# Merging the weight loads, splitting M bank by bank, and preparing key tiles 16 to 23 in unit 4 of an eight-core attention kernel

**Profile.** One profiled execution on the slowest core, in us unless ns is written; L12 is line 12 of the kernel. 1 busy time (PEld: TensorE's weight loads), 2 busy tenths in 40 slices (PEclk: granted clock), 3 DMA queues, 4 the chain that ended last, 5 costly groups with the idle time before them and its releaser, 6 DMA issues.

```text
span 241.7 us, 3127 instructions; the slowest of 8 cores (237.4 to 241.7 us)
## 1 busy us (share of the span) xinstructions
PE 223.2 (92%) x1042; PEld 105.5 (44%) x1042; DVE 155.4 (64%) x326; ACT 105.4 (44%) x181; POOL 53.8 (22%) x128
## 2 busy tenths in 40 slices
PE   6999999999988799999692999999999999889993
PEld 5212274844433344444240444444444444345672
DVE  0087298769999229959891568585294966662633
ACT  2419675278379004094953183292816404050000
POOL 1036100220350000768465230653000000000000
PEclk9999999999999999999798899999999999999998
DMA  3998989999999984789999829549665446413201
GB/s 106 191 366 300 177 230 244 190 298 328 186 220 203 183 216 132 100 152 120 208 223 198 176 47 217 92 140 185 106 106 141 104 87 174 87 29 58 83 37 56
DMA packets 73951, 39.26 MB, mean 162 GB/s; under 512 B 68048, under 2 KB 68304, under 8 KB 72912
## 3 DMA queue, kind: packets, MB, share of 16 engines
q1 hardware_dynamic: 73936, 39.07, 74.0%
HBM read 21.24 MB, written 1.05 MB: 92 GB/s over the span
## 4 chain that ended last, share of the span: by engine, by line
PE 55%; DVE 14%; DMA 8%; ACT 7%; POOL 5%; SPq 5%; issue 5%; ACTq 0%
PE o_bank L472 22%; PE z_bank L459 21%; DMA hT<-wq 4%; PE z_bank L498 4%; DVE s_buf L802 3%; DMA pT<-p_pair 2%; ACT r_buf L606 2%; SPq L298 2%; PE z_bank L418 2%; DVE s_buf L788 2%; DVE stats L739 2%; DVE mask L796 2%; DVE h_all L761 1%; DMA hT<-h_all 1%; POOL h_all L397 1%
## 5 line engine op out<-in xcount | busy, mean ns | idle before, releaser
L459 PE MATMUL z_bank<-hT,g_pair 128*128 128x512 f16 x384 | 86.9, 384 | 6.1 <-DMA hT<-h_all 5.7
L472 PE MATMUL o_bank<-h_all,pT 128*128 128x512 f16 (+1 forms) x384 | 84.8, 378 | 4.5 <-DMA pT<-p_pair 4.5
L459 PEld LDWEIGHTS z_bank<-hT,g_pair 128*128 128x128 f16 x384 | 37.6, 99 | 53.0 <-issue 9.9
L472 PEld LDWEIGHTS o_bank<-h_all,pT 128*128 128x128 f16 x384 | 37.7, 99 | 48.8 <-DMA pT<-p_pair 6.2
L640 ACT ACTIVATE s_buf<-s_buf,exp_bias,kappa 128x1024 f32<-128x1024 f32 x16 | 19.8, 1239 | 63.5 <-DVE neg_exp_bias L810 63.5
L788 DVE SCALAR_TENSOR_TENSOR s_buf<-z_bank,q_bias,adj_buf 128x512 f32<-128x512 f32 x32 | 23.5, 746 | 32.1 <-PE z_bank L459 32.0
L739 DVE BATCH_NORM_STATS2 stats<-h_all 128x6 f32<-128x512 f32 x32 | 20.4, 681 | 12.5 <-DMA h_all<-x 12.4
L385 POOL TENSOR_TENSOR newton<-rstd 128x4 f32<-128x4 f32 x24 | 8.8, 366 | 84.5 <-DVE rstd L732 83.2
L815 DVE TENSOR_TENSOR p_pair<-s_buf,p_pair 128x1024 f16<-128x1024 f32 x16 | 19.6, 1223 | 9.6 <-ACT p_pair L651 9.6
L397 POOL TENSOR_TENSOR h_all<-r_buf,h_all 128x512 f16<-128x512 f32 x16 | 20.3, 1268 | 20.6 <-ACT h_all L618 20.4
L606 ACT ACTIVATE r_buf<-h_all,shift,rstd 128x512 f32<-128x512 f32 x16 | 12.9, 808 | 20.0 <-POOL shift L393 20.0
(11 more groups left out here) (108 smaller groups left out, 188.0 us busy)
## 6 DMA issues: line engine op xcount, KB each, us to landing
adj_buf<-adj_t SPq DMA_DIRECT2D x16, 512.0 KB, 5.5
h_all<-x SPq DMA_DIRECT2D x7, 1024.0 KB, 11.8
hT<-wk SPq DMA_DIRECT2D x4, 256.0 KB, 7.4
hT<-wq SPq DMA_DIRECT2D x4, 256.0 KB, 7.6
h_all<-x SPq DMA_DIRECT2D x4, 256.0 KB, 8.7
wv_all<-wv_t SPq DMA_DIRECT2D x1, 1024.0 KB, 7.7
wv_all<-x SPq DMA_DIRECT2D x1, 1024.0 KB, 6.8
out<-wv_all SPq DMA_DIRECT2D x3, 256.0 KB, 2.5
```

The lines of the kernel that those rows point to most:

```text
L459: mm = pe.matmul(z_bank[i % Z_BANKS][:, :], g_pair[:, b, k, c * P:(c + 1) * P], hT[:, k_group % 2, half, a, k, :], start=(k == 0 and m == ...
L472: mm = pe.matmul(bank[:, cols], pT[n % 2][:, b, j, :], h_pair[:, GROUP_TILES * k_group + j, a, cols], start=(j == 0 and m == 0), stop=(j = ...
```

**Old kernel.**

- median of 2 runs: 243.48 us
- profiled execution's own time: 243.51 us
- its span (slowest of 8 cores): 241.7 us (cores 237.4 to 241.7)
- TensorE matmul busy: 223.2 us, 92%
- VectorE busy: 155.4 us, 64%
- ScalarE busy: 105.4 us, 44%
- GpSimd busy: 53.8 us, 22%
- DMA: 39.26 MB, 74.0% of 16 engines' span
- scores L459, 384 matmuls: 86.9 us busy, 6.1 us idle before
- weighing L472, 384 matmuls: 84.8 us busy, 4.5 us idle before
- statistics of a tile, L739, 32 of them: 20.4 us busy, 681 ns mean
- f32 products of M, L418: 16.6 us busy, 1.7 us idle before

**Computes.**

```python
h = maximum(layernorm(x), 0)          # x 4096x512, f32
q = h @ W_q.T + b_q                   # W 512x512
k = h @ W_k.T + b_k
v = h @ W_v.T + b_v
z = (q @ k.T) / sqrt(512)
s = z * adj                           # adj 4096x4096, 0/1
s = where(s == 0, -10000, s)
out = x + relu(softmax(s, axis=1) @ v)
```

**Modification.** The host puts both weights, row by row, and the two biases beside them into one array of 128 x 4 x 1026 values. It is loaded in three transfers (chunk 0, chunk 1, chunks 2 and 3) where there were eight transfers of weights and two of biases, and the first four tiles of x come in one transfer instead of four, ahead of the last weights. TensorE sums the squares' partials (`total_bank`) before the last chunk's products rather than between them, and both small groups of products with the edge rows now stand ahead of the last product (before, one of the two). ScalarE alternates the high half of a bank of M with the rectification of tiles 4 to 7, and VectorE puts the low half of the last bank behind the first `dot_u`, and the low halves of tiles 5 to 7 behind those of G. In unit 4 VectorE makes the statistics of tiles 16 to 23 between its two evacuations, ScalarE splits tiles 16 to 19 before the unit's exponential, and GpSimd does roots(5) before its first low half; tiles 20 to 23 follow behind the exponentials of units 4 and 5 (before, of units 5 and 6), and the statistics of tiles 24 to 31 begin one unit earlier.

```diff
+H_TURNED = 4 * KC * HALF
...
+W_COLS = 2 * DIM + 2
+W_PARTS = (slice(0, 1), slice(1, 2), slice(2, KC))
...
-STATS_IN = {4: range(16, 20), 5: range(20, 24)}
-STATS_IN.update({n: range(12 + 2 * n, 14 + 2 * n) for n in range(6, 10)})
-ROOTS_IN = {4: 4, 5: 5, 7: 6, 9: 7}
-LOW_IN = {5: (16, 17, 18), 6: (19, 20), 7: (21, 22, 23)}
+STATS_IN = {n: range(14 + 2 * n, 16 + 2 * n) for n in range(5, 9)}
+ROOTS_IN = {6: 6, 8: 7}
+LOW_IN = {4: (16, 17, 18, 19), 5: (20, 21), 6: (22, 23)}
...
+        hT = h_turned[:, 0:2 * H_TURNED].rearrange("p (b h s k n) -> p b h s k n", b=2, h=2, s=2, k=KC)
+
+        w_all = h_turned[:, H_TURNED:H_TURNED + 2 * KC * W_COLS].bitcast(F32).rearrange("p (k n) -> p k n", k=KC)
+        wk_all, wq_all = w_all[:, :, 0:DIM], w_all[:, :, DIM:2 * DIM]
+        b_cols = [w_all[:, :, 2 * DIM + j] for j in range(2)]
...
-            def load_w(e):
-                sp.dma_start(wk_all[:, e, :], wk[e * P:(e + 1) * P, :]).then_inc(wk_loaded[e], 16)
-                sp.dma_start(wq_all[:, e, :], wq[e * P:(e + 1) * P, :]).then_inc(wq_loaded[e], 16)
-
-            def load_first_x(t):
-                sp.dma_start(h_all[:, t, :], x_quads[0][:, t, :]).then_inc(x_first_loaded[t], 16)
+            def load_w(i):
+                es = W_PARTS[i]
+                sp.dma_start(w_all[:, es, :], w_rows[:, es, :]).then_inc(w_loaded[i], 16)
...
                     sp.wait_ge(m_ready, KC)
                     sp.wait_ge(squared, 2 * KC + 1)
+                    sp.wait_ge(b_product_ready, 1)
...
             load_w(0)
-            sp.dma_start(b_cols[:, 0, :], bq).then_inc(b_loaded[0], 16)
-            sp.dma_start(b_cols[:, 1, :], bk).then_inc(b_loaded[1], 16)
             load_w(1)
-            for t in range(QUAD):
-                load_first_x(t)
+            load_x(0)
+            load_w(2)
             load_x(1)
-            load_w(2)
-            load_w(3)
             load_adj(0)
...
-            for b in range(5):
+            for b in range(6):
                 roots(b)
-            for t in range(16, 19):
-                low_h(t)
-            roots(5)
-            for t in range(19, 24):
+            for t in range(16, 24):
...
-                edge_row(w_row_bank, wk_all, wk_loaded, 0, e)
+                edge_row(w_row_bank, wk_all, 0, e)
                 product_m(e, 1)
-                edge_row(u_bank, wq_all, wq_loaded, 1, e)
+                edge_row(u_bank, wq_all, 1, e)
                 product_m(e, 2)
                 product_m(e, 3)
-            edge_row(w_row_bank, wk_all, wk_loaded, 0, KC - 1)
-            product_m(KC - 1, 0)
-            edge_row(u_bank, wq_all, wq_loaded, 1, KC - 1)
+            edge_row(w_row_bank, wk_all, 0, KC - 1)
             pe.wait_ge(ones_ready, 1)
             pe.wait_ge(square_sum_ready, 2)
             pe.wait_ge(b_part_ready, 1)
             pe.matmul(total_bank, ones[:, :], scalar_part[:, :], start=True, stop=True).then_inc(total_ready, 1)
+            product_m(KC - 1, 0)
+            edge_row(u_bank, wq_all, 1, KC - 1)
             product_m(KC - 1, 1)
             product_m(KC - 1, 2)
-            pe.wait_ge(row_copied, 2)
-            pe.matmul(u_bank[:, :], ones[0:1, :], edge_rows[0:1, 1, :], start=True, stop=True).then_inc(u_row_ready, 1)
-            product_m(KC - 1, 3)
+            pe.wait_ge(row_copied, 1)
             pe.wait_ge(factors_ready, 1)
             for d in range(KC):
                 mm = pe.matmul(w_bank[:, d:d + 1], edge_rows[0:1, 0, d * P:(d + 1) * P], ones[0:1, 0:1], start=True, stop=True)
             mm.then_inc(edge_ready, 1)
+            pe.wait_ge(row_copied, 2)
+            pe.matmul(u_bank[:, :], ones[0:1, :], edge_rows[0:1, 1, :], start=True, stop=True).then_inc(u_row_ready, 1)
+            product_m(KC - 1, 3)
             pe.wait_ge(moved[0][0], 16 * QUAD)
...
             squares_of(0)
             squares_of(1)
-            squares_of(2)
             rectify(0)
             rectify(2)
-            squares_of(3)
+            squares_of(2)
             for t in range(QUAD):
                 high_h(t)
+            squares_of(3)
+            sc.activation(b_square[:, :], b_cols[0], ACT.Square, accum_out=squares[:, 0, KC:KC + 1]
+                          ).then_inc(squared, 1)
             copy_row(0, w_row_bank)
             copy_row(1, u_bank)
-            for t in range(QUAD, 2 * QUAD):
-                rectify(t)
             act.wait_ge(scale_ready, 1)
             for k in range(KC):
                 high_m(k)
+                rectify(QUAD + k)
             for t in range(QUAD, 2 * QUAD):
                 high_h(t)
             act.wait_ge(g_shift_ready, 1)
...
+                if n == QT:
+                    for t in LOW_IN[n]:
+                        rectify(t)
+                        high_h(t)
...
-            moments(1)
-            v.tensor_tensor(b_product[:, :], b_cols[:, 0, :], b_cols[:, 1, :], ALU.mult).then_inc(b_product_ready, 1)
+            for t in range(QUAD):
+                low_h(t)
+            for i in range(len(W_PARTS)):
+                dve.wait_ge(w_loaded[i], 16)
+            v.tensor_tensor(b_product[:, :], b_cols[0], b_cols[1], ALU.mult).then_inc(b_product_ready, 1)
             dve.wait_ge(b_product_ready, 1)
             v.tensor_reduce(scalar_part[:, 2:3], b_product[:, :], AX_X, ALU.add).then_inc(b_part_ready, 1)
             dve.wait_ge(squared, 2 * KC + 1)
             v.tensor_reduce(scalar_part[:, 0:1], squares[:, 0, :], AX_X, ALU.add).then_inc(square_sum_ready, 1)
             v.tensor_reduce(scalar_part[:, 1:2], squares[:, 1, 0:KC], AX_X, ALU.add).then_inc(square_sum_ready, 1)
-            for t in range(QUAD):
-                low_h(t)
+            moments(1)
             dve.wait_ge(total_ready, 1)
...
-            for k in range(KC):
-                low_m(k)
+            low_m(0)
+            low_m(1)
+            low_m(2)
             dve.wait_ge(edge_ready, 1)
             v.tensor_scalar(g_shift[:, :], w_bank, up[:, 0:1], H_SCALE * G_SCALE, ALU.mult, ALU.mult
                             ).then_inc(g_shift_ready, 1)
             dot_u(0)
-            dot_u(1)
-            for t in range(QUAD, 2 * QUAD):
-                low_h(t)
+            low_m(3)
+            for c in range(1, QT):
+                dot_u(c)
+            low_h(QUAD)
             for c in range(KC):
                 low_g(0, c)
-            dot_u(2)
-            dot_u(3)
+            for t in range(QUAD + 1, 2 * QUAD):
+                low_h(t)
...
                 evacuate(n, 0)
+                if n == QT:
+
+                    for b in (4, 5):
+                        for t in ROOTS[b]:
+                            row_stats(t)
+                        moments(b)
                 evacuate(n, 1)
...
+    w_rows = _np.concatenate([given["L0_gnn_W_k"], given["L0_gnn_W_q"], given["L0_gnn_b_q"][:, None],
+                              given["L0_gnn_b_k"][:, None]], axis=1).reshape(P, KC, W_COLS)
+    shared = {"w_rows": w_rows, "wv_t": given["L0_gnn_W_v"].T, "bv": given["L0_gnn_b_v"]}
```

More of the change, by code:

```diff
@@ L60, with adj_preln_attention @@
 WV_AT = 12
-def adj_preln_attention(nc, x, adj_t, wq, bq, wk, bk, wv_t, bv, out):
+def adj_preln_attention(nc, x, adj_t, w_rows, wv_t, bv, out):
     ctx = ExitStack()
@@ L76, in adj_preln_attention @@
         h_all = sb("h_all", [P, TILES, DIM], F32)
-        hT = sb("hT", [P, 2, 2, 2, KC, HALF], F16)
+        h_turned = sb("h_turned", [P, 2 * H_TURNED + 4 * KC], F16)
         s_buf = [sb(f"s_buf{u}", [P, SPAN], F32) for u in range(S_BUFS)]
@@ L93, in adj_preln_attention @@
         first_exp = sb("first_exp", [P, 1], F32)
-        b_cols = sb("b_cols", [P, 2, KC], F32)
         b_product = sb("b_product", [P, KC], F32)
@@ L134, in adj_preln_attention @@
         h_pair = h_all[:, :, :].rearrange("p t n -> p (t n)").bitcast(F16).rearrange("p (t s n) -> p t s n", n=DIM, s=2)
-        w_all = hT[:, 1, :, :, :, :].rearrange("p h s k n -> p (h s k n)").bitcast(F32).rearrange(
-            "p (w k n) -> p w k n", w=2, k=KC)
-        wq_all, wk_all = w_all[:, 0, :, :], w_all[:, 1, :, :]
+        hT = h_turned[:, 0:2 * H_TURNED].rearrange("p (b h s k n) -> p b h s k n", b=2, h=2, s=2, k=KC)
+        w_all = h_turned[:, H_TURNED:H_TURNED + 2 * KC * W_COLS].bitcast(F32).rearrange("p (k n) -> p k n", k=KC)
+        wk_all, wq_all = w_all[:, :, 0:DIM], w_all[:, :, DIM:2 * DIM]
+        b_cols = [w_all[:, :, 2 * DIM + j] for j in range(2)]
         m_pair = o_sum[:, :, :].rearrange("p t n -> p (t n)").bitcast(F16).rearrange("p (s k n) -> p s k n", s=2, k=KC)
@@ L178, in adj_preln_attention @@
         turns_of_o = [(c, range(KC), ht_bank) for c in range(QT - 1)] + [(QT - 1, range(0, 2), ht_bank), (QT - 1, range(2, KC), o_bank[0])]
[L180 to L183, removed]
+        w_loaded = [sem(f"w_loaded{i}") for i in range(len(W_PARTS))]
         x_loaded = [sem(f"x_loaded{g}") for g in range(QUADS)]
@@ L259, in batch_of, with w_part @@
             return next(b for b, tiles in enumerate(ROOTS) if t in tiles)
```

(42 more changed lines are left out.)

**Outcome.** Change in run time: -0.45%.

The changed kernel takes 241.85 us, median of 35 runs; the kernel before takes 242.62 us, median of 32. The ratio of the two is 0.9955, with an interval of 0.9938 to 0.9971: the change gains 0.45%, about 1.1 us, where 6.5 us were forecast (237.0 us, range 233.5 to 241.0).

What follows compares the result with a forecast made beforehand. TensorE, busy 92% of the span, was taken to bound the kernel. Gains of 2 (start), 4.7 (tile wait) and 1 us (115 to 120 us), less about 1 for a new wait, were written as 6.5 us: 237.0 us, range 233.5 to 241.0.

Steps and rivals of the forecast that it cites:

- The middle's idle hole takes the preparation for nothing: Unit 4, 80 to 85 us: VectorE busy 0.71 us, ScalarE none; about 6 us of statistics and moments fit before the second evacuation.
- The wait for tiles 16 to 19 is worth 4.7 us, and 1 us more at 115 us: At 125 to 131 us TensorE's 4.7 us wait for transposed tiles goes, and about 1 of 2 us idle at 115 to 120.
- A new wait costs about 1 us: Unit 4: ScalarE's exponential behind four tiles and the probabilities' transpose behind four others cost about 1 us.
- the strongest way to the other side: Rival: both queues hold back unit 4's probabilities, TensorE stalls there and in units 5 and 6 by 7 to 8 us, 244 us; slower: 0.03.
- The first score comes 1.5 to 2 us earlier: First stage: fewer weight waits and an earlier first score, net of the added small products, gain 1.5 to 2 us.
- the 0.4 us wait at the first score: First score: splitting banks as they come and taking G's low halves before those of tiles 5 to 7 ends a 0.37 us wait.
- the 1.7 us of the forecast: Start: the f32 products waited 1.7 us for weights; most of that was expected to go with the new transfers.
- The term of 1 us for the small products ahead of the last product: First stage: a second group of small products ahead of the last product gives back about 1 us.

**Why the prediction was wrong.**

**The main cause.** The change gained 1.1 us instead of 6.5 because it took one stall away and made another of the same size. The unit-4 part took away TensorE's wait for transposed tiles at 125 us, and at the same time pushed the 1 MB load of W_v in SyncE's queue from 87 us, where it had landed well before anything urgent followed, to 99.7 us, directly ahead of the transpose of unit 4's probabilities. That transpose then landed after 8.6 us instead of 4.3, and TensorE stood still for 4.9 us and ran the next 24 matmuls in 7.8 us instead of 5.3. With nothing changed but the order of two statements, so that the load goes out ahead of the key tiles' transposes, the kernel takes 234.29 us, a ratio of 0.9660 against 0.9955. The difference, 0.0295 of 242.6 us, is 7.2 us; the stall and the half-clock stretch in core 0's trace are 4.9 + 7.79 - 5.35 = 7.3 us, where 5.35 us is what the same 24 matmuls take with the load out of the way.

**"The middle's idle hole takes the preparation for nothing": right.** I argued that eight statistics and the moments, about 6 us, fit between the two evacuations of unit 4. On core 0 the second evacuation came at 88.6 us, and at 89.6 in the kernel before; the transposes of tiles 16 to 19 were issued from 94.1 to 99.6 us, and the scores of unit 8 no longer wait for tiles. The reason that I gave for the hole, that TensorE waits there for transposed probabilities, was only a small part of it: on the slowest core TensorE was busy for 3.9 of the 5 us from 80 to 85, and VectorE waited 7.2 us on core 0 for TensorE to make the second scores of unit 4.

**"The wait for tiles 16 to 19 is worth 4.7 us, and 1 us more at 115 us": right in kind, too small, and the tiles misread.** With the unit-4 part alone, and the W_v load out of the way, the kernel took 235.10 us, ratio 0.9694, which is 7.4 us; TensorE was then busy without a gap from 115 to 120 us on the slowest core, where it had been idle for 2 us. The term left out what stands behind a long stall. Core 0 of the kernel before shows it in the timeline:

```profile
77.39 2.75 PE L459 MATMUL z_bank<-hT,g_pair 128*128 128x512 f16 x12 [0.46 <-DMA hT<-h_all]
...
121.61 2.75 PE L459 MATMUL z_bank<-hT,g_pair 128*128 128x512 f16 x12
...
129.32 5.28 PE L459 MATMUL z_bank<-hT,g_pair 128*128 128x512 f16 x12 [4.96 <-DMA hT<-h_all]
```

Twelve such matmuls take 2.75 us after a wait of 0.5 us, and 5.28 after one of 5.0: 5.0 + 2.5 = 7.5 us in all. On the eight cores the wait is 4.2 to 6.7 us and the twelve behind it lose 1.3 to 2.5; the slowest core, 7, has 4.7 + 1.5 us there, and at 115 us another 2.1 us of waiting with 1.7 us lost in the 24 matmuls behind it. On core 0 the granted clock was 1.00 from 120 to 125 us and 0.51 from 130 to 135 us, near the lower of its levels, 1.2 of 2.4 GHz. The Trainium skill, "TensorE: Matmul & The Clock Gate", Part 1, has an idle TensorE fall to 1.2 GHz and come back with work; the trace agrees, with 0.51 behind the wait of 5.0 us.

The tiles waited for were not 16 to 19. Each half of a unit's scores is twelve matmuls, the first on tiles 16 to 19 and the second on 20 to 23. The first half of unit 8 ran at 121.61 us without a wait, and the second waited, for tiles 21 to 23, whose transposes were issued only from 122.88 us. In the changed kernel the transposes of tiles 20 to 23 are issued at 107.69 and 116.36 us, and it is this, more than the early tiles 16 to 19, that closed the hole.

**"A new wait costs about 1 us": the step that failed.** I priced two delays for unit 4's probabilities, ScalarE's exponential behind four tiles and their transpose behind four others, and took about 1 us for both. Those two were sized well: with the load first, unit 4's weighing waits 1.1 us at the most on any core, and the longest wait of any weighing is 1.3 us; with the load two units later, one core waits 2.8 us there and the others at most 0.8. What I did not look for was a third thing in the same queue: a transfer that the text of the diff does not touch, but whose place in time follows from it. It cost 7.2 us. I had named a stall of 7 to 8 us as the strongest way to the other side, and that its size was that of the one that came is luck: I had put it down to the two queues, and its cause was the W_v load.

The Trainium skill, "DMA: Bandwidth & Descriptors", section "Queues, rings and completion order", says that each DMA engine consumes the descriptors of one ring in order, and that SyncE's DMAs share one row of rings. The trace agrees: 1 MB issued 0.7 us ahead doubled the transpose's time to land, 8.6 against 4.3 us, and SyncE itself was held 6.58 us in issuing it, against 2.33 us with the load elsewhere. No run here tells the order in the rings from the sharing of the 16 engines between the two transfers.

**"The first score comes 1.5 to 2 us earlier": too much.** The new first stage alone measured 243.03 us, a ratio of 1.0003. Averaged over the eight cores the first score began at 38.6 us before and at 38.7 us with it. But single executions scatter: over the five profiled kernels with the new start these means run from 37.6 to 38.7 us (38.1 in the mean), against 38.6 and 38.7 us in the two with the old one. By these traces the start thus brings the first score about 0.6 us earlier in the mean, and the 243.03 us show nothing of it.

In the trace of the new start alone, the wait for the third chunk of weights, 0.4 to 2.1 us before, is gone on all cores but one (0.3 us), and the 0.4 us wait at the first score went too, as argued. But of the 1.7 us of the forecast, 1.2 was the slowest core's wait at the very first product, whose weights already went out first in the kernel before; that wait did not shrink but rose from 0.4 to 1.1 us on average over the eight cores. The first product began at 5.8 us instead of 5.1 on average (5.5 in the other four traces with the new start): TensorE now waits for one transfer of 513 KB. The statistics of tiles 4 to 7 began at 19.1 us instead of 16.3 on average, since the last weights now go ahead of their 1 MB of x; the low halves of the first tiles and the sums of squares stand behind them on VectorE, and TensorE, which now needs the sum before the last chunk's products, waited for it up to 1.1 us. The term of 1 us for the small products ahead of the last product was no loss at all: from the start of the last product to the projection it is 1.1 us on average instead of 2.0. In the better-placed middle the new start was faster by 0.8 us (234.29 against 235.10 us), with the first score only 0.1 us earlier on average in the two traces; where these 0.8 us come from stays open.

**The sum.** Measured: 7.4 us from the unit-4 part, about 0.8 from the start beside it, less 7.2 for the stall: about 1.0, against the 1.1 us of the ratio. These are differences of the same ratios, so their sum is no check of its own. Forecast: 4.7 + 1 + 2 - 1, which is 6.7 and was written as 6.5. The middle, net of the 1 us for new waits, was put at 4.7 and measured 7.4; the start was put at 2 and measured 0.8; the stall behind the load was put at nothing and measured 7.2, and that is the miss.

**What to carry to other kernels.**

A queue's program order is a schedule: when a wait is put ahead of a transfer, everything behind it moves too. Before such a change, list what follows in the same queue, and ask of each large transfer when it will now go out and which small, urgent one comes next; the answer here was worth 3% and an exchange of two statements. And price a stall of TensorE by its length and by the slow stretch behind it together: on core 0 of this kernel 5 us of waiting cost 7.5.

**What the runs showed of the hardware that was not expected.**

- A 1 MB load issued 0.7 us ahead of a transpose on the same queue made it land in 8.6 us instead of 4.3. Two units later, where the load again stood directly ahead of a transpose (113.55 and 114.22 us on core 0), the longest landing was 7.7 us there and 7.5 to 8.1 on the eight cores, and TensorE waited for it 0.2 us at the most, since that transpose had slack.
- What a wait of TensorE costs behind it varied. In the kernel before, each core's wait of 4.2 to 6.7 us was followed by twelve matmuls that took 4.1 to 5.3 us instead of 2.75. A wait of 2.8 us, with the load of W_v issued two units later, lost nothing behind it (24 matmuls in 5.35 us), and one of 2.1 us in the kernel before lost 1.7 us (24 in 7.04).
- The start differs by core and run more than by kernel: the first score began between 37.5 and 40.4 us on the cores of the kernel before, and between 35.9 and 40.3 us with the new start and the load first. The first pair of f32 matmuls took 1.1 us on some cores and 2.1 us on others.
